# A one-layer decoder on one core: another order of the stages' steps, and cross-attention values from rounded parts in five passes

## The chip, the cores and the metric

One core of one Trainium2 chip runs the whole layer for 16 sequences in one launch. The metric is device time in microseconds (us). The kernel before takes 965.21 us (median of 3 runs, 964.54 to 967.6). About 0.3% is what such a measurement can tell from no change.

## The reference

For each of 16 sequences (256 tokens, width 256): causal self-attention with 16 heads of 16 and a linear position bias, residual, layer norm; cross-attention with 16 heads of 64 over 120 context rows of width 192, residual, layer norm; three 256x256 matrices in a row, a bias and tanh, residual, layer norm. All in float32.

```python
x = _layernorm(x + _L0_attn_ref(x, Wq, Wk, Wv, Wo))            # softmax(q k^T / 4 + bias) v, then Wo
x = _layernorm(x + _L0_xattn_ref(x, ctx_768, Wq, Wk, Wv, Wo, bo))
#   k = context @ Wk;  v = context @ Wv  (192 -> 1024);  softmax(q k^T / 8) v, then Wo + bo
x = _layernorm(x + _L0_ffn_ref(x, weight, aux_weight1, aux_weight2, bias))   # tanh(x W A1 A2 + bias)
```

## The kernel before, in words

The work of one sequence is cut into six stages. X makes q and k of the self-attention (and its rounded inputs), A does the scores, softmax and values of self-attention, R is its output product, residual and norm, B is the cross-attention, S its output product, residual and norm, C the feed-forward part. An iteration i runs stage X of sequence i+2, A of i+1, R and B of i, S and C of i-1 (OFFSET, line 53). Iterations -2 to 1 and the last three are written out; 2 to 13 are a loop.

ORDER (line 50) is one written list of steps, such as `A.n0` or `B.cv0`, and every engine walks the same list, doing its share of each step in that order: TensorE (PE) the products, ScalarE (ACT) the copies, roundings and exponentials, VectorE (DVE) maxima, rests, norms, GpSimd (POOL) rests of rounded values and 1/sqrt. An engine that waits in one step holds up its own later steps. SyncE (SP) issues all DMAs from a list of its own (line 373): for iteration i the store of i-1, the shift row of the softmax, the next context, the next inputs, then q and k written out and read back in stacked form, each behind the one before it.

The steps of the list: `A.n0` to `A.n5` are score blocks whose row maxima DVE takes, `A.mt` turns the maxima, and ACT copies them so that two DMAs can put them in the stacked q as one more row (line 324); `A.s0` to `A.s5` are the scores again, now with shift, which ACT exponentiates; `A.o0`, `A.o1` multiply with the values, and DVE normalises. `B.ck`, `B.cv0`, `B.cv1`, `B.cq0`, `B.cq1` make keys, two halves of the values and the queries of the cross-attention; `B.n0` to `B.n3`, `B.mt`, `B.s0` to `B.s3`, `B.o0` to `B.o3` are as in A; `B.h0` to `B.h3` round the result on ACT and take the rest on POOL for `S.wo`. `R.wo` and `S.wo` are output products followed by the norm's statistics on DVE; `R.xn` and `S.xn` are the normalisation; `B.x1t` and `C.x2t` transpose its result; `C.ff` is the feed-forward product, `C.res` and `C.nrm` its norm; `X.x` rounds the input and `X.qk` makes q and k.

Products come in three forms on PE. Most take each operand as a rounded part and a rest (hi, lo, type fp32r) and add three passes (`product`, line 402). A few take plain float32 (`product_f32`, line 431): `R.wo`, `B.ck` and, here, `B.cv0` and `B.cv1`, whose float32 matmuls the profile records twice each. And the steps use the PE array in three ways: all of it (S, R, C, X.qk, v, ck, cq, cv, mt, the transposes), two halves of 64 rows (A.n, A.s, B.n, B.s), or four strips of 32 columns (A.o, B.o).

PSUM holds two slots of two banks for A, X and R, and two for B, S and C. Steps that need a slot take the two of their pool in turn, in the order of the list; before a step writes, PE waits until the last reader of the step two places earlier in its pool is done (`slot_free`, line 412, and LAST_READER, line 59). So the order decides which reader a step waits for.

Of the kernel before, what the change touches and what calls it, by code (L numbers as in the profile page):

```python
# [24 lines left out]
P = 128  # L25
# [4 lines left out]
H = 16  # L30
# [16 lines left out]

ORDER = ("A.n0 S.wo A.n1 R.wo S.xn A.n2 R.xn B.cv0 C.x2t A.v X.x A.n3 C.ff B.x1t C.res A.n4 B.ck B.cq0 A.n5 "  # L50
         "C.nrm B.cq1 A.mt B.n0 X.qk B.n1 A.s0 B.n2 A.s1 B.n3 A.s2 B.mt B.cv1 B.s0 A.o0 B.s1 A.s3 B.o0 A.s4 "
         "B.s2 B.h0 B.o1 A.s5 B.s3 B.h1 B.o2 B.o3 A.o1 B.h2 B.h3").split()
OFFSET = {"X": 2, "A": 1, "R": 0, "B": 0, "S": -1, "C": -1}
NO_FILL = ("xn", "res", "nrm", "x", "h0", "h1", "h2", "h3")
BY_BANK = ("ck", "cq0", "cq1", "qk")
SLOTS_OF = {"A": "AXR", "B": "BSC"}
FILLS = {k: [s for s in ORDER if s[0] in v and s[2:] not in NO_FILL] for k, v in SLOTS_OF.items()}
# [17 lines left out]
def steps_of(stage, parts=None):  # L75

    steps = [s[2:] for s in ORDER if s[0] == stage]
    if parts is None:
# [11 lines left out]
             [f"{w}{n}" for n in range(2) for w in ("turn", "rec", "den", "even", "odd", "out")],  # L90
    "dve_r": "add stat0 stat1 aggr0 aggr1 norm0 norm1".split(),
    "pool_r": "veps rstd x1b".split(),
    "act_b": steps_of("B", {"ck": "k_hi0 k_hi1", "x1t": "x_hi", "cq0": "q0_bank0 q0", "cq1": "q1_bank0 q1",
                            "cv0": "v0", "cv1": "v1", "mt": "mt",
                            "s0": "e0", "s1": "e1", "s2": "e2", "s3": "e3",
                            **{f"h{n}": f"o_hi{n}" for n in range(4)}}),
    "dve_b": steps_of("B", {"ck": "k_lo0 k_lo1", "x1t": "x_lo", "cq0": "q_lo0_bank0 q_lo0", "cq1": "q_lo1_bank0 q_lo1",
                            **{f"n{n}": f"m{n}" for n in range(4)},
                            **{f"o{n}": f"turn{n} rec{n} den{n} out{n}" for n in range(4)}}),
    "pool_b": [f"o_lo{n}" for n in range(4)],  # L100
    "dve_s": "add stat0 stat1 aggr0 aggr1 norm0 norm1".split(),
    "pool_s": "veps rstd".split(),
    "act_c": "y_hi tanh".split(),
# [2 lines left out]
}  # L106


def build_layer(nc, xT, x, cT, wqT, wkT, wvT, woS, xwq, xwk, xwv, xwo, bo, fwT, fa1, fa2, fb,
                ident_in, mask_in, alibi_in, out):  # L110
    NB = x.shape[0]
    scr = [[nc.dram_tensor(f"scr_{w}_{p}", [D, T], F32).ap() for p in ("hi", "lo")] for w in ("q", "k")]
    with ExitStack() as ctx:
# [16 lines left out]
        def pair(name, shape):  # L130
# [80 lines left out]
        ld_xT, ld_x, ld_c = sem("ld_xT"), sem("ld_x"), sem("ld_c")  # L211
        ld_const = sem("ld_const")
        ld_plain = sem("ld_plain")
        ld_w = [sem(f"ld_w{n}") for n in range(5)]
        ld_alibi, ld_bias, ld_ffn = sem("ld_alibi"), sem("ld_bias"), sem("ld_ffn")
        w_split = sem("w_split")
# [65 lines left out]
        def _(sp):  # L282
# [118 lines left out]
        def _(pe):  # L401
# [129 lines left out]
            def b_(fill, b, again):  # L531
# [1 line left out]
                if fill in NO_FILL:  # L533
                    return
                slot_free("B", fill, b)
                if fill in ("ck", "cv0"):
                    pe.wait_ge(ld_c, 16 * b + 16)
                    if not again:
                        pe.wait_ge(ld_plain, 16 * len(PLAIN))
                if fill == "ck":  # L540
# [4 lines left out]
                            mm.then_inc(sems["pe_b"], 1)  # L545
                elif fill in ("cv0", "cv1"):
                    n = int(fill[2])
                    mm = product_f32(S[0:NK, 0, :], lambda k: c_T[:, k, :],
                                     lambda k: w_xv[:, k, n * 512:(n + 1) * 512], range(KC))
                elif fill == "x1t":  # L550
                    wait(pe, "dve_r", b, "norm1")
                    for t in range(NT):
                        for k in range(KD):
                            mm = nc.tensor.transpose(S[:, 0, k * T + t * P:k * T + (t + 1) * P],
                                                     x1[:, t, k * P:(k + 1) * P], ident)
                elif fill in ("cq0", "cq1"):
                    n = int(fill[2])
                    if n == 0:
                        wait(pe, "act_b", b, "x_hi")
                        wait(pe, "dve_b", b, "x_lo")  # L560
                    for m in range(4):
                        mm = product(S[:, m // 2, (m % 2) * T:(m % 2 + 1) * T],
                                     lambda p, k: w_xq[p][:, k, (4 * n + m) * P:(4 * n + m + 1) * P],
                                     lambda p, k: X1[p][:, k, :], range(KD))
                        if m == 1:
                            mm.then_inc(sems["pe_b"], 1)
                elif fill[0] == "n":
                    n = int(fill[1])

                    half_, t = n // 2, n % 2  # L570
                    if n in (0, 2):
                        wait(pe, "act_b", b, f"q{half_}")
                    for i in range(4):
                        m = 4 * half_ + i
                        for j in range(2):
                            rows = slice(DX * j, DX * j + DX)
                            mm = nc.tensor.matmul(S[:, j, i * NK:(i + 1) * NK], cq[0][rows, m, t * P:(t + 1) * P],  # L577
                                                  ck[0][rows, m, :], start=True, stop=True)
                elif fill == "mt":
                    wait(pe, "dve_b", b, "m3")  # L580
# [100 lines left out]
        def _(act):  # L681
# [132 lines left out]
        def _(dve):  # L814
# [220 lines left out]
        def _(pool):  # L1035
# [106 lines left out]
```

## Time and profile before

| | |
|---|---|
| median of three runs | 965.21 us |
| the profiled execution's own time | 973.47 us |
| its span, first to last instruction | 971.6 us |
| TensorE's mean granted clock in it | 0.948 of 2.4 GHz |
| busy: PE, weight loads (PEld), DVE, ACT, POOL | 90%, 70%, 65%, 37%, 18% |

In the timeline, a line gives start, length, engine, line of the kernel, operation, output and inputs, count, and in brackets the idle time before it with what ended it. A run of equal matmuls is one line. Neighbouring matmuls overlap by the modelled tail of each, so the cost of a step is the distance from its start to the start of the next. Times are from the start of the span.

### The profile page before, as it was taken

Reading aid. Unit: us, or ns where it says so; the run is one execution under the profiler, and the core shown is the slowest. Engines: PE = TensorE matmul, PEld = TensorE weight load, DVE = VectorE, ACT = ScalarE, POOL = GpSimd, SP = SyncE. Lnnn points to the kernel's source line nnn. Section 1 sums busy time; section 2 is a strip of 40 time slices with the busy share of each in tenths; the row PEclk is TensorE's granted clock in tenths of the full one; section 3 lists DMA queues with packets and bytes.
Section 4 is the critical chain, followed back from the end, with each engine's and each line's share of the span. In section 5 each row is a group of like instructions: output and inputs, shape, how many; then the busy total and the mean of one; then the engine's idle time right before and its main releaser. Section 6 shows DMA issues by size and latency. Waiting matters only on the chain.

```text
span 971.6 us, 24029 instructions
## 1 busy us (share of the span) xinstructions
PE 869.9 (90%) x9168; PEld 682.6 (70%) x9168; DVE 632.2 (65%) x1182; ACT 359.3 (37%) x569; POOL 173.8 (18%) x198
## 2 busy tenths in 40 slices
PE   3478999999999999999999999999999999999874
PEld 3357677786868778786868778686868777775744
DVE  6326575676758676776758676775758676675542
ACT  2032424335252524344252524344252524334230
POOL 2001030212213030212213030212213030212111
PEclk9568898999999999999999999999999998998986
DMA  5640210304031220304030210303030210300000
GB/s 183 185 148 20 85 52 25 113 24 125 11 114 31 81 64 19 115 22 123 18 112 25 87 58 28 106 22 123 22 114 20 92 52 30 94 23 6 11 1 11
DMA packets 64304, 63.04 MB, mean 65 GB/s; under 512 B 9016, under 2 KB 60344, under 8 KB 63952
## 3 DMA queue, kind: packets, MB, share of 16 engines
q1 hardware_dynamic: 64272, 62.59, 20.8%
q8 instruction: 23, 0.38, 0.2%
q14 instruction: 9, 0.07, 0.0%
HBM read 41.31 MB, written 20.97 MB: 64 GB/s over the span
## 4 chain that ended last, share of the span: by engine, by line
issue 40%; PE 34%; DVE 14%; POOL 7%; ACT 2%; SPq 2%; DMA 1%; POOLq 0%; DVEq 0%; ACTq 0%
PE ps_B L407 15%; PE ps_B L434 6%; POOL cq_lo L1068 5%; PE ps_A L407 4%; DVE nmax L856 2%; DVE r L818 2%; PE ps_A L481 2%; PE ps_B L612 1%; DVE nmax_x L921 1%; PE ps_A L459 1%; SPq L320 1%; DVE h_f L967 1%; POOL rs L1041 1%; PE ps_B L637 1%; DVE mv L824 1%
## 5 line engine op out<-in xcount | busy, mean ns | idle before, releaser
L856 DVE TENSOR_REDUCE nmax<-ps_A 128x4 f32<-128x1024 f32 (+1 forms) x96 | 116.8, 1219 | 23.9 <-PE ps_A L459 21.6
L1068 POOL TENSOR_TENSOR cq_lo<-x,cq_hi 128x512 fp32r<-128x512 f32 x32 | 40.7, 1273 | 436.8 <-ACT cq_hi L768 436.8
L749 ACT COPY cv<-ps_B 120x512 f32<-120x512 f32 x32 | 18.8, 587 | 204.1 <-PE ps_B L434 204.1
L407 PE MATMUL ps_B<-w_xo_hi,cq_hi 128*128 128x256 f32 x256 | 74.5, 291 | 12.5 <-POOL cq_lo L1068 12.5
L863 DVE STREAM_TRANSPOSE turned<-ps_A 128x512 f32<-128x512 f32 x32 | 22.8, 712 | 95.6 <-PE ps_A L514 95.6
L779 ACT ACTIVATE p_x<-ps_B 120x1024 f32<-120x1024 f32 x64 | 65.5, 1025 | 40.9 <-PE ps_B L597 40.9
L612 PE MATMUL ps_B<-p_x,cv 120*32 120x256 f32 x1024 | 68.1, 383 | 12.1 <-DVE x L940 8.8
L459 PE MATMUL ps_A<-mask_b,ident_b 64*128 64x256 bf16 (+2 forms) x768 | 78.2, 282 | 0.0
L407 PE MATMUL ps_B<-x_hi,w_xq_hi 128*128 128x256 f32 x256 | 74.8, 292 | 0.0
L730 ACT ACTIVATE p_old<-ps_A 128x1024 f32<-128x1024 f32 x64 | 65.4, 1024 | 24.3 <-PE ps_A L459 24.2
L407 PE MATMUL ps_B<-w_xo_hi,cq_lo 128*128 128x256 f32 x256 | 72.7, 284 | 0.0
L407 PE MATMUL ps_B<-w_xo_lo,cq_hi 128*128 128x256 f32 x256 | 72.6, 284 | 0.0
L481 PE MATMUL ps_A<-k_st,q_st 50*128 50x256 f32 (+1 forms) x512 | 55.7, 318 | 18.3 <-DMA k_st<-scr_k_lo 13.0
L407 PE MATMUL ps_B<-x_hi,w_xq_lo 128*128 128x256 f32 x256 | 71.9, 281 | 0.0
L407 PE MATMUL ps_B<-x_lo,w_xq_hi 128*128 128x256 f32 x256 | 71.7, 280 | 0.0
L921 DVE TENSOR_REDUCE nmax_x<-ps_B 128x8 f32<-128x960 f32 x64 | 70.7, 1147 | 1.3 <-PE ps_B L577 1.3
L434 PE MATMUL ps_B<-w_xv,c_T 96*120 96x512 f32 x128 | 70.1, 674 | 0.0
L927 DVE STREAM_TRANSPOSE turned<-ps_B 128x256 f32<-128x256 f32 x64 | 28.5, 446 | 60.5 <-PE ps_B L612 60.5
L481 PEld LDWEIGHTS ps_A<-k_st,q_st 50*128 50x128 f32 x512 | 37.7, 195 | 39.2 <-issue 21.1
L407 PEld LDWEIGHTS ps_B<-w_xo_hi,cq_hi 128*128 128x128 f32 x256 | 49.5, 193 | 18.5 <-POOL cq_lo L1068 11.5
L764 ACT CAST cq_hi<-ps_B 128x512 fp32r<-128x512 f32 x64 | 37.6, 587 | 65.8 <-PE ps_B L407 65.8
L909 DVE TENSOR_TENSOR cq_lo<-ps_B,cq_hi 128x512 fp32r<-128x512 f32 x64 | 44.1, 690 | 27.3 <-ACT cq_hi L764 27.2
(140 smaller groups left out, 2217.5 us busy)
## 6 DMA issues: line engine op xcount, KB each, us to landing
q_st<-scr_q_hi SPq DMA_DIRECT2D x128, 64.0 KB, 2.1
k_st<-scr_k_hi SPq DMA_DIRECT2D x128, 64.0 KB, 2.1
x_T<-in_xT SPq DMA_DIRECT2D x16, 256.0 KB, 2.9
scr_q_hi<-q_hi SPq DMA_DIRECT2D x16, 256.0 KB, 3.1
scr_q_lo<-q_lo SPq DMA_DIRECT2D x16, 256.0 KB, 3.2
scr_k_hi<-k_hi SPq DMA_DIRECT2D x16, 256.0 KB, 3.4
scr_k_lo<-k_lo SPq DMA_DIRECT2D x16, 256.0 KB, 3.5
q_st<-scr_q_lo SPq DMA_DIRECT2D x64, 64.0 KB, 2.1
```

The costliest lines, as they stand in the source:

```text
L407: mm = nc.tensor.matmul(dst, lhs(a, k), rhs(c, k), start=(first and n == 0), stop=(last and n == 3 * len(ks) - 1))
L434: mm = nc.tensor.matmul(dst, lhs(k), rhs(k), start=(first and k == ks[0]), stop=(last and k == ks[-1]))
L459: mm = nc.tensor.matmul(diag, ident_b[rows, part, :], mask_b[rows, which, part, 0:per, sub], start=False, stop=True, skip_group_check=True)
L481: nc.tensor.matmul(S[:, j, i * keys:(i + 1) * keys], q_st[rows, m, qt], k_st[rows, m, 0:keys], start=(i == 0), stop=True, skip_group_check ...
L612: mm = nc.tensor.matmul(dst, wt, p_x[0:NK, n % 2, 2 * (j % 2) + j // 2, :], start=True, stop=True, tile_position=(0, SLOT * j))
L730: nc.scalar.activation(dst, S[:].rearrange("p k c -> p (k c)"), ACT.Exp, scale=HD ** -0.5).then_inc(s, 1)
L764: nc.scalar.copy(cq[0][:, m:m + 2].rearrange("p m c -> p (m c)"), S[:, bank, :]).then_inc(s, 1)
L779: nc.scalar.activation(p_x[0:NK, n % 2].rearrange("p j c -> p (j c)"), S[0:NK].rearrange("p k c -> p (k c)"), ACT.Exp, scale=DX ** -0.5).t ...
L856: nc.vector.tensor_reduce(dst, src, AX.X, ALU.max, negate=True).then_inc(s, 1)
L909: nc.vector.tensor_tensor(lo, S[:, bank, :], hi.bitcast(F32), ALU.subtract).then_inc(s, 1)
L921: nc.vector.tensor_reduce(nmax_x[:, t, 8 * half_:8 * half_ + 8].rearrange("p (i j) -> p j i", j=2), S[:, :, 0:4 * NK].rearrange("p j (i c) ...
L1068: nc.gpsimd.tensor_tensor(lo, o_raw[n % 2][:], hi.bitcast(F32), ALU.subtract).then_inc(sems["pool_b"], 1)
```

## The change

Two things. First, ORDER is another list, so each engine's work, the PSUM slots, and the semaphore counts follow it; SP's own list keeps its order. Second, the values of the cross-attention are made from rounded parts. The context comes a second time, as `c_f`: rows 0 to 127 of its 192, and rows 128 to 191 twice, one above the other. ACT rounds it (new step `B.cs`, `c_hi`), POOL takes the rest (`c_lo`), and the weights are split once, at the start: w_hi and w_lo for rows 0 to 127, and for the other 64 rows a tile whose upper half is hi and lower half lo. Each half of the values is then five fp32r passes of 512 columns. `c_T` stays, for `B.ck`. The raw weights are loaded into `p_x`, after all other setup weights were read from there, ahead of `w_o`.

```diff
-ORDER = ("A.n0 S.wo A.n1 R.wo S.xn A.n2 R.xn B.cv0 C.x2t A.v X.x A.n3 C.ff B.x1t C.res A.n4 B.ck B.cq0 A.n5 "
-         "C.nrm B.cq1 A.mt B.n0 X.qk B.n1 A.s0 B.n2 A.s1 B.n3 A.s2 B.mt B.cv1 B.s0 A.o0 B.s1 A.s3 B.o0 A.s4 "
-         "B.s2 B.h0 B.o1 A.s5 B.s3 B.h1 B.o2 B.o3 A.o1 B.h2 B.h3").split()
+ORDER = ("B.cs A.n0 S.wo R.wo S.xn A.n1 B.cv0 C.x2t R.xn A.v C.ff A.n2 A.n3 X.x C.res B.x1t B.ck A.n4 A.n5 C.nrm B.cq0 "
+         "A.mt B.cq1 B.n0 A.s0 A.s1 B.n1 A.s2 B.n2 B.n3 X.qk B.cv1 B.mt A.o0 B.s0 B.s1 A.s3 B.o0 B.o1 B.h0 A.s4 B.s2 "
+         "B.h1 A.s5 B.s3 B.o2 B.h2 B.o3 A.o1 B.h3").split()
...
                 sp.dma_start(c_T[:], cT[b]).then_inc(ld_c, 16)
+                sp.dma_start(c_f[:], cF[b]).then_inc(ld_c, 16)
...
+            sp.dma_start(xv_raw, xwv.rearrange("p k n -> p (k n)")).then_inc(ld_xv, 16)
             sp.dma_start(PLAIN[0][1][:], PLAIN[0][0]).then_inc(ld_plain, 16)
...
-                    mm = product_f32(S[0:NK, 0, :], lambda k: c_T[:, k, :],
-                                     lambda k: w_xv[:, k, n * 512:(n + 1) * 512], range(KC))
+                    if n == 0:
+                        wait(pe, "pool_b", b, "c_lo")
+                        if not again:
+                            pe.wait_ge(xv_split, 3)
+                    cols = slice(n * 512, (n + 1) * 512)
+                    w_hi, w_lo, w_both = w_xv[0][:, 0, cols], w_xv[1][:, cols], w_xv[0][:, 1, cols]
+                    for i, (c, w) in enumerate(((c_hi[:, 0, :], w_hi), (c_lo[:, 0, :], w_hi), (c_hi[:, 0, :], w_lo),
+                                                (c_hi[:, 1, :], w_both), (c_lo[:, 1, :], w_both))):
+                        mm = nc.tensor.matmul(S[0:NK, 0, :], c, w, start=i == 0, stop=i == 4)
...
+                if fill == "cs":
+                    act.wait_ge(ld_c, 32 * b + 32)
+                    if again:
+                        wait(act, "pe_b", b - 1, "cv1")
+                    nc.scalar.copy(c_hi[:], c_f[:]).then_inc(s, 1)
...
+                if fill == "cs":
+                    wait(pool, "act_b", b, "c_hi")
+                    nc.gpsimd.tensor_tensor(c_lo[:], c_f[:], c_hi[:].bitcast(F32), ALU.subtract).then_inc(sems["pool_b"], 1)
...
+                nc.scalar.copy(w_xv[0][:].rearrange("p k n -> p (k n)"), xv_raw).then_inc(xv_split, 1)
...
+                nc.vector.tensor_tensor(w_xv[0][P // 2:P, 1, :], xv_raw[P // 2:P, H * DX:2 * H * DX],
+                                        w_xv[0][P // 2:P, 1, :].bitcast(F32), ALU.subtract).then_inc(xv_split, 1)
...
+                nc.gpsimd.tensor_tensor(w_xv[1][:], xv_raw[:, 0:H * DX], w_xv[0][:, 0, :].bitcast(F32), ALU.subtract)\
```

## Rows read from the trace of the kernel before

**Rows 1.** Waits of PE, 240 to 784 us: who ended them, us, times, longest.
```profile
PE ps_B L582 <- DVE nmax_x L921: 6.8, 10, 0.7
PE ps_B L407 <- POOL cq_lo L1068: 6.4, 11, 0.6
PE ps_B L612 <- DVE x L940: 5.3, 10, 0.5
PE ps_B L577 <- DVE nmax_x L921: 3.8, 10, 0.4
PE ps_A L481 <- DVE nmax L856: 2.6, 10, 0.3
```

**Rows 2.** Timeline of PE, one iteration from A.s5 to the next S.wo.
```profile
449.89 0.66 PE L501 MATMUL ps_A<-q_st,k_st 51*128 51x128 f32 x8
...
450.55 0.47 PE L592 MATMUL ps_B<-cq_hi,ck_hi 64*120 64x256 f32 x2
...
451.98 1.07 PE L612 MATMUL ps_B<-p_x,cv 120*32 120x256 f32 x16
...
453.30 1.05 PE L612 MATMUL ps_B<-p_x,cv 120*32 120x256 f32 x16
...
457.60 0.39 PE L407 MATMUL ps_B<-w_xo_hi,cq_hi 128*128 128x256 f32 x1 [0.59 <-POOL cq_lo L1068]
457.82 0.28 PE L407 MATMUL ps_B<-w_xo_hi,cq_lo 128*128 128x256 f32 x1
...
463.19 0.28 PE L407 MATMUL ps_B<-w_xo_lo,cq_hi 128*128 128x256 f32 x1
463.40 0.66 PE L481 MATMUL ps_A<-k_st,q_st 50*128 50x128 f32 x8
...
464.33 1.99 PE L434 MATMUL ps_A<-w_o,o_s 128*128 128x256 f32 x8
...
467.20 1.98 PE L434 MATMUL ps_B<-w_xv,c_T 96*120 96x512 f32 x4
469.06 0.66 PE L637 MATMUL ps_B<-ident,x 128*128 128x128 f32 x4
...
512.00 0.39 PE L407 MATMUL ps_B<-w_xo_hi,cq_hi 128*128 128x256 f32 x1 [0.59 <-POOL cq_lo L1068]
```

**Rows 3.** Timeline of ACT: the rounding of B.h2, and two exponentials.
```profile
455.57 0.62 ACT L768 CAST cq_hi<-x 128x512 fp32r<-128x512 f32 x1 [2.08 <-DVE x L940]
...
489.63 2.05 ACT L730 ACTIVATE p_old<-ps_A 128x1024 f32<-128x1024 f32 x2 [0.48 <-PE ps_A L459]
```

**Rows 4.** Timeline of POOL: the rest of B.h2.
```profile
456.27 1.27 POOL L1068 TENSOR_TENSOR cq_lo<-x,cq_hi 128x512 fp32r<-128x512 f32 x1 [1.42 <-ACT cq_hi L768]
```

**Rows 5.** Timeline of DVE: B.o2's turn, then S.wo's, R.wo's and S.xn's first work.
```profile
453.55 0.45 DVE L927 STREAM_TRANSPOSE turned<-ps_B 128x256 f32<-128x256 f32 x1 [1.62 <-PE ps_B L612]
...
463.62 0.69 DVE L818 TENSOR_TENSOR r<-ps_B,x1b 128x512 f32<-128x512 f32 x1 [1.71 <-PE ps_B L407]
...
466.45 0.69 DVE L818 TENSOR_TENSOR r<-ps_A,x_n 128x512 f32<-128x512 f32 x1
...
468.27 0.73 DVE L828 TENSOR_SCALAR x<-r,mv,rs 128x256 f32<-128x256 f32 x2
```

**Rows 6.** Timeline of ACT and PE, iteration 14: the shift row's copy, and A.s0.
```profile
868.89 0.36 ACT L717 CAST shift<-ps_A 16x256 fp32r<-16x256 f32 x1
...
872.01 0.50 PE L501 MATMUL ps_A<-q_st,k_st 51*128 51x256 f32 x4 [1.58 <-DMA q_st<-shift]
```

**Rows 7.** Timeline of PE in iteration 0: A.n1, ahead of R.wo.
```profile
75.03 1.00 PE L481 MATMUL ps_A<-k_st,q_st 50*128 50x128 f32 x8 [2.88 <-DMA k_st<-scr_k_lo]
```

**Rows 8.** Granted clock: page's 40 slices; windows (length, busy of engines, PEclk, DMA share, GB/s).
```profile
PEclk9568898999999999999999999999999998998986
...
817.00:818.00 1.00, 0.72 (x12) 0.72 (x14) 1.00 (x2) 0.97 (x1) 0.00 (x0) 1.00 0.00 0
...
820.00:840.00 20.00, 19.33 (x261) 11.93 (x259) 8.86 (x22) 9.97 (x13) 2.56 (x2) 0.85 0.40 126
```

More of the change, by code:

```diff
@@ L44 @@
 R_ALL = R_MAX + 1
-ORDER = ("A.n0 S.wo A.n1 R.wo S.xn A.n2 R.xn B.cv0 C.x2t A.v X.x A.n3 C.ff B.x1t C.res A.n4 B.ck B.cq0 A.n5 "
-         "C.nrm B.cq1 A.mt B.n0 X.qk B.n1 A.s0 B.n2 A.s1 B.n3 A.s2 B.mt B.cv1 B.s0 A.o0 B.s1 A.s3 B.o0 A.s4 "
-         "B.s2 B.h0 B.o1 A.s5 B.s3 B.h1 B.o2 B.o3 A.o1 B.h2 B.h3").split()
+ORDER = ("B.cs A.n0 S.wo R.wo S.xn A.n1 B.cv0 C.x2t R.xn A.v C.ff A.n2 A.n3 X.x C.res B.x1t B.ck A.n4 A.n5 C.nrm B.cq0 "
+         "A.mt B.cq1 B.n0 A.s0 A.s1 B.n1 A.s2 B.n2 B.n3 X.qk B.cv1 B.mt A.o0 B.s0 B.s1 A.s3 B.o0 B.o1 B.h0 A.s4 B.s2 "
+         "B.h1 A.s5 B.s3 B.o2 B.h2 B.o3 A.o1 B.h3").split()
 OFFSET = {"X": 2, "A": 1, "R": 0, "B": 0, "S": -1, "C": -1}
-NO_FILL = ("xn", "res", "nrm", "x", "h0", "h1", "h2", "h3")
+NO_FILL = ("cs", "xn", "res", "nrm", "x", "h0", "h1", "h2", "h3")
 BY_BANK = ("ck", "cq0", "cq1", "qk")
@@ L92 @@
     "pool_r": "veps rstd x1b".split(),
-    "act_b": steps_of("B", {"ck": "k_hi0 k_hi1", "x1t": "x_hi", "cq0": "q0_bank0 q0", "cq1": "q1_bank0 q1",
+    "act_b": steps_of("B", {"cs": "c_hi", "ck": "k_hi0 k_hi1", "x1t": "x_hi", "cq0": "q0_bank0 q0", "cq1": "q1_bank0 q1",
                             "cv0": "v0", "cv1": "v1", "mt": "mt",
@@ L99 @@
                             **{f"o{n}": f"turn{n} rec{n} den{n} out{n}" for n in range(4)}}),
-    "pool_b": [f"o_lo{n}" for n in range(4)],
+    "pool_b": steps_of("B", {"cs": "c_lo", **{f"h{n}": f"o_lo{n}" for n in range(4)}}),
     "dve_s": "add stat0 stat1 aggr0 aggr1 norm0 norm1".split(),
@@ L106, with build_layer @@
 }
-def build_layer(nc, xT, x, cT, wqT, wkT, wvT, woS, xwq, xwk, xwv, xwo, bo, fwT, fa1, fa2, fb,
+def build_layer(nc, xT, x, cT, cF, wqT, wkT, wvT, woS, xwq, xwk, xwv, xwo, bo, fwT, fa1, fa2, fb,
                 ident_in, mask_in, alibi_in, out):
@@ L135, in build_layer @@
         w_xk = sb("w_xk", [PC, KC, H * DX])
-        w_xv = sb("w_xv", [PC, KC, H * DX])
+        w_xv = [sb("w_xv_hi", [P, KC, H * DX], F32R), sb("w_xv_lo", [P, H * DX], F32R)]
         w_xo = pair("w_xo", [P, MX, D])
@@ L179, in build_layer @@
         c_T = sb("c_T", [PC, KC, NK])
+        c_f = sb("c_f", [P, KC, NK])
+        c_hi = sb("c_hi", [P, KC, NK], F32R)
+        c_lo = sb("c_lo", [P, KC, NK], F32R)
         ck = pair("ck", [P, MX, NK])
@@ L206, in build_layer @@
                        den[:].rearrange("p n c -> p (n c)"), turned[:]]
+        xv_raw = stage[0]
         ffn_stage = [x1, x1b, x2]
@@ L213, in build_layer @@
         ld_plain = sem("ld_plain")
+        ld_xv, xv_split = sem("ld_xv"), sem("xv_split")
         ld_w = [sem(f"ld_w{n}") for n in range(5)]
@@ L246, in wait_apart @@
                 eng.wait_ge(q, v)
-        PLAIN = [(woS, w_o), (xwk, w_xk), (xwv, w_xv)]
+        PLAIN = [(woS, w_o), (xwk, w_xk)]
         WEIGHTS = [(wqT, w_q, stage[0][:, 0:512]), (wkT, w_k, stage[0][:, 512:1024]), (wvT, w_v, stage[0][:, 1024:1536]),
@@ L535, in b_ @@
                 slot_free("B", fill, b)
-                if fill in ("ck", "cv0"):
-                    pe.wait_ge(ld_c, 16 * b + 16)
+                if fill == "ck":
+                    pe.wait_ge(ld_c, 32 * b + 32)
                     if not again:
@@ L734, in b_ @@
                 s = sems["act_b"]
-                if fill == "ck":
+                if fill == "cs":
[3 more added lines that the diff above has]
+                    nc.scalar.copy(c_hi[:], c_f[:]).then_inc(s, 1)
+                elif fill == "ck":
                     wait(act, "pe_b", b, "ck_bank0")
@@ L803, in output_weights @@
             def output_weights():
+                act.wait_ge(ld_xv, 16)
+                nc.scalar.copy(w_xv[0][:].rearrange("p k n -> p (k n)"), xv_raw).then_inc(xv_split, 1)
                 act.wait_ge(ld_w[4], 64)
@@ L1025, in output_weights @@
             def output_weights():
+                dve.wait_ge(xv_split, 1)
+                nc.vector.tensor_tensor(w_xv[0][P // 2:P, 1, :], xv_raw[P // 2:P, H * DX:2 * H * DX],
+                                        w_xv[0][P // 2:P, 1, :].bitcast(F32), ALU.subtract).then_inc(xv_split, 1)
                 for n in range(4):
@@ L1063, in b_ @@
             def b_(fill, b, again):
-                if fill[0] == "h":
+                if fill == "cs":
+                    wait(pool, "act_b", b, "c_hi")
+                    nc.gpsimd.tensor_tensor(c_lo[:], c_f[:], c_hi[:].bitcast(F32), ALU.subtract).then_inc(sems["pool_b"], 1)
+                elif fill[0] == "h":
                     n = int(fill[1])
@@ L1087, in ones_rows, with values_lo @@
                 pool.wait_ge(set_dve, N_SET)
-            run_iterations(pool, {-1: ones_rows}, X=x_step, A=nothing, R=r_, B=b_, S=s_, C=c_)
+            def values_lo():
+                pool.wait_ge(xv_split, 1)
+                nc.gpsimd.tensor_tensor(w_xv[1][:], xv_raw[:, 0:H * DX], w_xv[0][:, 0, :].bitcast(F32), ALU.subtract)\
+                    .then_inc(xv_split, 1)
+            run_iterations(pool, {-1: ones_rows, 0: values_lo}, X=x_step, A=nothing, R=r_, B=b_, S=s_, C=c_)
 def kernel(x, ctx_768, L0_attn_Wq, L0_attn_Wk, L0_attn_Wv, L0_attn_Wo, L0_xattn_Wq, L0_xattn_Wk, L0_xattn_Wv,
@@ L1101, in rows, with halves @@
         return np.ascontiguousarray(w.reshape(-1, p, w.shape[-1]).transpose(1, 0, 2))
+    def halves(w):
+        w = np.asarray(w)
+        return np.ascontiguousarray(np.stack([w[..., :P, :], np.concatenate([w[..., P:, :]] * 2, -2)], -2))
     x = np.ascontiguousarray(x)
@@ L1125 @@
         "cT": np.asarray(ctx_768).transpose(0, 2, 1).reshape(nb, KC, PC, NK).transpose(0, 2, 1, 3),
+        "cF": halves(np.asarray(ctx_768).transpose(0, 2, 1)),
         "wqT": rows(np.asarray(L0_attn_Wq).T), "wkT": rows(np.asarray(L0_attn_Wk).T), "wvT": rows(np.asarray(L0_attn_Wv).T),
         "woS": rows(wo.reshape(-1, D)),
-        "xwq": rows(L0_xattn_Wq), "xwk": rows(L0_xattn_Wk, PC), "xwv": rows(L0_xattn_Wv, PC),
+        "xwq": rows(L0_xattn_Wq), "xwk": rows(L0_xattn_Wk, PC), "xwv": halves(L0_xattn_Wv),
         "xwo": rows(xwo.reshape(-1, D)), "bo": np.asarray(L0_xattn_bo),
```

## The prediction

> **What bounds the kernel now.** I read the page's busy shares first, then PE's waits, then PE's timeline of one iteration. PE is busy nine tenths of the span, far ahead of every other engine, and its waits are small: over 544 us and ten iterations the five kinds of rows 1 are all there is. Per iteration they are 0.68 (B.mt for the last maxima), 0.58 (S.wo for the rests of B.h2, 6.4 / 11), 0.53 (B.o1 for a slot that B.o0's normalisation frees), 0.38 (B.n3 for maxima) and 0.26 (A.n2), together 2.43 us [rows 1]. Two starts of S.wo are 512.00 - 457.60 = 54.40 us apart [rows 2], so about 52 us of each iteration are matmuls one behind the other. There are 13 such full distances, two shorter ones (no X.qk, then no A), a start-up and an end. What shortens or lengthens PE's own chain in an iteration counts 13 times; work of other engines counts only where PE waits for it.
>
> **The values in five passes.** B.cv0 takes 469.06 - 467.20 = 1.86 us [rows 2]. The trace has no fp32r pass of 512 columns. The nearest row is S.wo: 47 passes of 256 columns start between 457.82 and 463.19, 5.37 / 46 = 0.117 us each [rows 2]. So a pass of 512 costs at most 0.234, and at least 512 columns at 2.4 GHz, 0.213. I take the middle, 0.224. B.cv0 has 1.86 - 8 x 0.213 = 0.15 us that is not streaming, which I keep: 5 x 0.224 + 0.15 = 1.27. Saved: 0.59 per half, **1.18 us** per iteration (1.08 to 1.28).
>
> What this adds elsewhere lies beside PE. The rounding of c_f is 240 columns where B.h2's is 512 and 0.62 us on ACT [rows 3], so some 0.3 us (0.2 to 0.6); the rest on POOL some 0.6 (0.5 to 1.27, the 512-column row [rows 4]). Both come first in the iteration and B.cv0 needs them after A.n0, S.wo, R.wo and A.n1, some 9 us later. c_f itself was loaded an iteration earlier. If that cover were gone the price would be their 0.9 us. On POOL, c_lo stands ahead of S.wo's 1/sqrt, which is wanted only after S.wo's 5.8 us.
>
> **Fewer changes of PE's form.** From S.wo's last pass to A.n1's first is 463.40 - 463.19 = 0.21 us, where passes of one form follow at 0.117 [rows 2]: going from the whole array to 64-row halves costs 0.09. The old list changes form (whole array, halves, strips) 24 times per iteration; the new one, with R.wo behind S.wo, A.n2 with A.n3, A.n4 with A.n5, the maxima blocks together, B.s0, B.s1 and A.s3 together, B.o0 with B.o1, 15 times. 9 x 0.093 = **0.84 us** saved. The other kinds of change are not in these rows; from nothing (0) to the tail of a pass, 0.28 - 0.117 = 0.16 us [rows 2], that is 1.5 us.
>
> The Trainium skill's page TensorEngine Tiling (Array Packing), section Tiling Modes, says that a change of tiling mode drains TensorE. If a drain cost the whole modelled tail it would be 9 x 0.16 = 1.47 us in place of 0.84 and the sum some 8 us lower; the 0.09 us of the row is less than a tail, so I go by the row.
>
> **The waits that go.** With X.qk (24 passes) and B.cv1 between B.n3 and B.mt, the last maxima are ready; B.n3's and A.n2's maxima have other work in between as well; B.o1 now takes the slot that B.s1's exponential frees. I take all **2.43 us** away and then ask what is late in the new list.
>
> **The waits that come.** Five places, walked with rows 2 to 6.
> 1. C.x2t. Before, it started at 469.06, just as S.xn's norm ended (468.27 + 0.73 = 469.00) [rows 5]. Now, counted from S.wo's same last pass at 463.19, R.wo follows at 463.31 and gives its result at 465.3 (1.99 long) [rows 2]. DVE does S.wo's statistics from 463.62 for 1.82 us (as 466.45 to 468.27), then R.wo's, 1.82, to 467.25, then S.xn, 0.73, to 468.0 [rows 5]. PE has R.wo (1.9), A.n1 (464.33 - 463.40 = 0.93) and the shorter B.cv0 (1.27) to do: it is at C.x2t at 467.4. Wait **0.6** (0 to 0.9). C.ff then stands close behind its roundings, **0.1**.
> 2. A.s0. The shift row needs 872.01 - 869.25 = 2.76 us from the end of its copy [rows 6]. X.qk used to lie between; now only B.cq1 (24 passes, 2.8) and B.n0 (under 0.66). The copy (0.36) stands on ACT behind B.cq0's last rounding (0.62): 3.7 us against 3.4. Wait **0.3** (0 to 1).
> 3. A.s2 writes where A.s0 was, so waits for an exponential of 1.02 us (2.05 / 2) [rows 3], with A.s1 and B.n1 in between: **0.2** (0 to 0.6).
> 4. B.s2 and B.s3 take the slots of B.o0 and B.o1. From B.o2's start to the end of its normalisation is 455.57 - 451.98 = 3.6 us, and one normalisation is 2.0 us of DVE (455.57 - 453.55) [rows 2, 3, 5]. With B.o0 at 0, PE has B.o0 and B.o1 (453.30 - 451.98 = 1.32 each) and A.s4 (at most A.s5's 0.66) to do, to 3.3: B.s2 waits **0.3**. It ends at 4.7, A.s5 at 5.4, and B.s3 needs B.o1's at 5.5: **0.1**. Together 0 to 1.
> 5. B.o3 needs B.s3's exponential, and ACT's list behind B.o0's end (3.6) reads h0, A.s4, B.s2, h1, A.s5, B.s3: two roundings and four exponentials, 2 x 0.55 + 4 x 0.95 with their overlap, to 8.5. PE is at B.o3 at 6.6 + 1.3 = 7.9: wait **0.6** (0 to 1.2). This wait stands for the one of S.wo: the rest of B.h2 ends 5.6 us after B.o2's start (456.27 + 1.27 - 451.98) [rows 2, 4], and PE now needs 1.3 + 0.6 + 1.3 + 1.4 + 1.0 up to S.wo.
>
> Sum: 2.2 us (0 to 4.7). On SP, the context's second transfer is one more issue behind B.cv1's end, ahead of writing and reading the stacked q and k; B.cv1 itself comes earlier, ahead of B.mt. PE waited for none of these DMAs in ten iterations [rows 1], so I put it at nothing; with that cover gone it would be like A.n1 in iteration 0, up to 2.88 us each time [rows 7]. C.nrm stays ahead of the shift row, so the store does not hold it up.
>
> **Sum.** Per iteration -2.43 - 1.18 - 0.84 + 2.2 = -2.25 us, 54.40 to 52.15. Times 13: -29. The two shorter iterations keep the values' 1.18 and some of the rest, about 1.5 each: -3.
>
> The clock: it is at half speed in parts of the start and the end, and in slices 5 to 8 and after 820 us inside the loop [rows 8]. There PE had run B.n2, B.n3 and A.s2 with its waits (busy 0.72 from 817 us on), and then the clock was at 1.2 GHz; the stretch from 820 to 840 us was granted 0.85, that is 3.0 us lost [rows 8]. The new list has fewer waits in that place. I count one such fall less: -3 (0 to -7).
>
> Start-up: splitting the values' weights is four roundings' worth on ACT (2.5 us), two of 1.27 on POOL and some 1.4 on DVE [rows 3 to 5]; A.s0 of iteration -1 stands bare before its shift row (2.76); in return R.wo goes ahead of A.n1, which waited 2.88 for its data [rows 7]. I put this at 0 (-3 to +3). The end, from the last S.wo on, has the same steps.
>
> The profiled execution took 973.47 us by its own time (span 971.6): 973.5 - 35 = 938.5. The median is 8.3 us below that execution, so the forecast for the median is **930 us**.
>
> **Rivals.**
> - Shorter still: changes of form cost a whole tail (1.47) and the new waits are 1.8. That is 1.0 us more per iteration: 930 - 13 = 917. For it: the second pass after a change starts 0.22 after the first, not 0.117 (457.60, 457.82) [rows 2]. Against: so it does in S.wo after a wait. Chance 0.18.
> - The waits only move: ACT's list in place 5 and DVE's in place 1 run later than walked, 3.5 us in all: 930 + 17 = 947. For it: both lists have no gap in my walk. Chance 0.19.
> - It doesn't do what it says: an fp32r pass of 512 columns costs what a float32 record does, 1.86 / 4 = 0.46 with its start. Five are 2.3, so 0.44 more per half and not 0.59 less: +2.1 per iteration, 957. Against: 256 columns at 0.117 [rows 2]. Chance 0.05.
> - Slower: the clock falls in every iteration. The new list has short waits close together in B.n0 to B.n3 and from B.o0 to B.o3, where only narrow products run; the old one fell after such a stretch [rows 8]. At 3.0 us each, 13 falls are 39: 930 + 39 = 969. It decides from 12 falls on. Against: slices 9 to 33, with such a stretch in each iteration, show none [rows 8]. Chance 0.08. The Trainium skill's TensorE: Matmul & The Clock Gate, "Why this matters for your kernels", warns that gaps between bursts send the clock back to half; here no gap before the fall was longer than 0.7 us, so this trace shows that busy narrow stretches do it too.
>
> **Numbers.** Forecast 0.50, rivals 0.18, 0.19, 0.05, 0.08. The forecast's own range, from half the waits' span and the passes' bounds, is 920 to 940. The range goes to 912 and 950, which takes in most of the first two rivals. Faster by over 0.3% (what a measurement can tell): 0.90; within it 0.03; slower 0.07.
>
> **What would show it.** S.wo's starts 52.2 us apart. B.cv0 and B.cv1 at 1.27 us, with five records each. PE's waits: B.mt's and S.wo's gone, C.x2t for DVE's norm 0.6 and B.o3 for an exponential 0.6 in every iteration. No fall of the clock between iterations 2 and 12. The forecast is wrong if the distance is above 53.3 or below 51.2; wrong in its reason if the distance holds but the two named waits are absent.

## The result, and the profile after

The changed kernel takes 915.6 us (median of 4 runs, 914.1 to 917.75); the kernel before took 966.4 beside it (964.54 to 971.36). The ratio is 0.944 [0.940, 0.948]: faster by 50.8 us where the forecast had 35. The 915.6 lies outside the forecast's own 920 to 940 and inside the wider 912 to 950. The profiled execution took 914.1 us, its span is 912.3.

The page after: the first busy line of part 1, and the clock's slices (PEclk, in tenths of full speed).

```profile
PE 825.4 (90%) x9200; PEld 686.4 (75%) x9200; DVE 637.5 (70%) x1183; ACT 359.6 (39%) x586; POOL 187.1 (21%) x215
...
PEclk9567999999999999999999999999999999999976
```

PE's share is what it was, so the kernel is still bound by its chain. The 8s that stood in slices 5 to 8 and behind 820 us [rows 8] are gone.

Waits of PE after, 223 to 738 us, ten iterations (same columns as [rows 1]):

```profile
PE ps_B L627 <- ACT p_x L799: 5.0, 10, 0.5
PE ps_B L652 <- DVE x L850: 4.3, 10, 0.4
PE ps_A L508 <- ACT p_old L745: 3.1, 10, 0.3
PE ps_A L508 <- DMA q_st<-shift: 2.0, 10, 0.2
```

None of the five waits of [rows 1] is left. The four new ones are B.o3, C.x2t, A.s2 and A.s0, together 1.44 us per iteration.

Timeline of PE after, one iteration from S.wo (482.98) to the next (534.36), to be laid beside [rows 2]:

```profile
473.59 0.50 PE L508 MATMUL ps_A<-q_st,k_st 51*128 51x256 f32 x4
473.94 0.34 PE L466 MATMUL ps_A<-mask_b,ident_b 64*128 64x128 bf16 x4
474.38 0.38 PE L607 MATMUL ps_B<-cq_hi,ck_hi 64*120 64x256 f32 x2
...
482.98 0.39 PE L414 MATMUL ps_B<-w_xo_hi,cq_hi 128*128 128x256 f32 x1
...
488.65 0.28 PE L414 MATMUL ps_B<-w_xo_lo,cq_hi 128*128 128x256 f32 x1
488.77 1.89 PE L441 MATMUL ps_A<-w_o,o_s 128*128 128x256 f32 x8
...
491.52 0.49 PE L564 MATMUL ps_B<-w_xv_hi,c_hi 128*120 128x512 f32 x1
491.86 0.39 PE L564 MATMUL ps_B<-w_xv_hi,c_lo 128*120 128x512 f32 x1
492.09 0.40 PE L564 MATMUL ps_B<-w_xv_lo,c_hi 128*120 128x512 f32 x1
492.32 0.40 PE L564 MATMUL ps_B<-w_xv_hi,c_hi 128*120 128x512 f32 x1
492.56 0.40 PE L564 MATMUL ps_B<-w_xv_hi,c_lo 128*120 128x512 f32 x1
493.39 0.66 PE L652 MATMUL ps_B<-ident,x 128*128 128x128 f32 x4 [0.43 <-DVE x L850]
...
516.82 0.39 PE L564 MATMUL ps_B<-w_xv_hi,c_hi 128*120 128x512 f32 x1
...
517.99 0.38 PE L597 MATMUL ps_B<-ident,nmax_x 128*16 128x128 f32 x2
...
527.56 0.38 PE L607 MATMUL ps_B<-cq_hi,ck_hi 64*120 64x256 f32 x2
...
528.69 1.07 PE L627 MATMUL ps_B<-p_x,cv 120*32 120x256 f32 x16
...
534.36 0.39 PE L414 MATMUL ps_B<-w_xo_hi,cq_hi 128*128 128x256 f32 x1
```

The distance of S.wo's starts is 534.36 - 482.98 = 51.38 us (51.37 over the steady iterations), where it was 54.40 [rows 2]. R.wo follows S.wo 0.12 us after the last pass's start, as one pass follows another. The passes of 512 columns stand 0.233 us apart (491.86 to 492.56); B.cv1 with them takes 517.99 - 516.82 = 1.17.

Where the profile's 59.3 us went (span 971.6 to 912.3):

| part | before | after | difference | forecast |
|---|---|---|---|---|
| up to the first S.wo | 128.1 | 123.7 | -4.4 | 0 |
| 13 full distances | 13 x 54.40 and two falls of the clock | 13 x 51.37 | -39.4, and -6.7 with the two falls | -29, and -3 |
| two shorter distances | 104.8 | 98.3 | -6.5 | -3 |
| from the last S.wo on | 25.3 | 23.0 | -2.3 | 0 |

(The two falls made two of the distances before 57.36 and 57.61, 6.2 us over 54.40; the other 0.5 of the 6.7 are the first and the last distance after, a little under 51.37.)

### The profile page after: what moved, and what is told of

Its sections match the earlier page's. It is cut to its first block, busy times and chain, and to the rows that moved or that the text cites. A ratio compares the mean times of both kernels' runs of the same rounds, so it can differ in the third digit from the quotient of the medians.

```text
span 912.3 us, 24220 instructions
## 1 busy us (share of the span) xinstructions
PE 825.4 (90%) x9200; PEld 686.4 (75%) x9200; DVE 637.5 (70%) x1183; ACT 359.6 (39%) x586; POOL 187.1 (21%) x215
## 4 chain that ended last, share of the span: by engine, by line
PE 55%; DVE 20%; issue 9%; ACT 7%; SPq 3%; DMA 3%; DVEq 1%; POOL 0%; ACTq 0%; POOLq 0%
PE ps_B L414 17%; PE ps_A L414 8%; PE ps_B L627 5%; DVE nmax L878 5%; DVE r L840 3%; PE ps_A L517 3%; PE ps_B L607 3%; ACT p_old L745 3%; PE ps_A L508 3%; DMA q_st<-shift 3%; PE ps_B L564 2%; PE ps_A L466 2%; ACT p_x L799 2%; PE ps_B L441 2%; PE ps_A L488 2%
## 5 line engine op out<-in xcount | busy, mean ns | idle before, releaser
L878 DVE TENSOR_REDUCE nmax<-ps_A 128x4 f32<-128x1024 f32 (+1 forms) x96 | 114.1, 1216 | 19.4 <-PE ps_A L466 17.0
L508 PE MATMUL ps_A<-q_st,k_st 51*128 51x128 f32 (+1 forms) x512 | 50.5, 301 | 14.0 <-DMA q_st<-shift 6.8
L441 PE MATMUL ps_B<-c_T,w_xk 96*128 96x120 f32 x512 | 59.8, 275 | 0.3 <-DVE h_f L989 0.3
L441 PEld LDWEIGHTS ps_B<-c_T,w_xk 96*128 96x128 f32 x512 | 58.4, 192 | 0.6 <-DVE h_f L989 0.6
```

Of the source, the lines that this page charges most:

```text
L441: mm = nc.tensor.matmul(dst, lhs(k), rhs(k), start=(first and k == ks[0]), stop=(last and k == ks[-1]))
L508: nc.tensor.matmul(S[:, j, i * nq:(i + 1) * nq], k_st[rows, m, keys], q_st[rows, m, qs], start=(i == 0), stop=True, skip_group_check=True)
L878: nc.vector.tensor_reduce(dst, src, AX.X, ALU.max, negate=True).then_inc(s, 1)
```

## The experiments

Times are medians, the ratio is to the kernel before on the same chip (969 to 971 us there). "Distance" is that of S.wo's starts in the steady iterations of the profile.

**The order alone.** The new list without B.cs, and the values as float32 products from `c_T`, as before; in the cut it is set against the changed kernel.

```diff
-ORDER = ("B.cs A.n0 S.wo R.wo ...
+ORDER = ("A.n0 S.wo R.wo ...
-                    for i, (c, w) in enumerate(((c_hi[:, 0, :], w_hi), ...
+                    mm = product_f32(S[0:NK, 0, :], lambda k: c_T[:, k, :], ...
```

> The new list of steps with the old float32 values (no B.cs, no five passes). Distance of two S.wo starts: 54.40 before, 51.37 with the whole change. Theory (the order brings most of it, and the shorter B.cv0 is partly lost to waiting for S.xn's norm): the wait at C.x2t (0.44) is gone because B.cv0 is long again, so 51.37 + 0.53 (B.cv1) + 0.09 = 52.0, time about 926 us. Rival (the two parts simply add): 51.37 + 1.07 = 52.4, about 932 us. Rival (the gain is the five passes): 53.3 or more, above 945 us.

Measured: 921.79 us (919.37 to 924.05), ratio 0.949 [0.944, 0.954], distance 51.86. Waits of PE, 223 to 738 us:

```profile
PE ps_B L612 <- ACT p_x L779: 5.0, 10, 0.5
PE ps_A L501 <- ACT p_old L730: 3.1, 10, 0.3
PE ps_A L501 <- DMA q_st<-shift: 0.2, 1, 0.2
```

The distance is the theory's 52.0 rather than the 52.4 of adding the parts. C.x2t doesn't wait here: the longer B.cv0 covers DVE's norm. So in the new list only 51.86 - 51.37 = 0.49 us of an iteration are the five passes' doing; the order gives the other 2.54.

**The five passes alone.** The changed kernel with the old list, B.cs ahead of it.

```diff
-ORDER = ("B.cs A.n0 S.wo R.wo S.xn A.n1 B.cv0 C.x2t R.xn ...
+ORDER = ("B.cs A.n0 S.wo A.n1 R.wo S.xn A.n2 R.xn B.cv0 C.x2t ...
```

> The five passes alone, in the old list with B.cs put first. Theory: there C.x2t already starts as S.xn's norm ends (469.06 against 469.00), so what B.cv0 saves becomes a wait at C.x2t and only B.cv1's 0.53 stays: distance 53.9, time about 957 us. Rival (the saving of both halves stays): 53.3, about 949 us.

Measured: 963.12 us (961.75 to 968.69), ratio 0.993 [0.989, 0.996]. The distance alternates, 53.86 and 55.36. Its new wait is C.x2t's; then its clock (windows as in [rows 8]), after B.n0 to B.n3 of one iteration, and in the same place of the one before:

```profile
PE ps_B L652 <- DVE x L850: 4.4, 10, 0.4
```

```profile
540.00:542.00 2.00, 1.62 (x26) 1.27 (x26) 2.00 (x3) 1.99 (x2) 0.00 (x0) 1.00 0.00 0
542.00:544.00 2.00, 1.32 (x15) 0.86 (x14) 1.38 (x2) 1.02 (x1) 0.00 (x0) 0.86 0.00 0
544.00:546.00 2.00, 2.00 (x6) 1.09 (x4) 0.00 (x0) 0.72 (x2) 0.00 (x0) 0.50 0.00 0
546.00:548.00 2.00, 2.00 (x25) 1.63 (x28) 0.00 (x0) 0.90 (x2) 0.00 (x0) 0.78 0.24 51
...
486.00:494.00 8.00, 6.94 (x99) 4.98 (x97) 3.76 (x5) 5.40 (x7) 0.00 (x0) 1.00 0.18 32
```

PE waited in B.n3 and B.mt, ran at 1.2 GHz (0.50) in the values that follow, and came back; each fall costs 55.36 - 53.86 = 1.5 us. Without a fall the passes save 54.40 - 53.86 = 0.54 in an iteration of the old list, as the theory had it. In this execution the falls take back 0.75 on the mean, which is more. But it was the slowest of the seven, at 968.69 us: five of the others took 961.75 to 964.47, at a mean granted clock of 0.947 to 0.952 where this one had 0.943. At 1.5 us each that is some three to five falls fewer (an estimate), so the fall in every second iteration holds for the profiled execution and not for all of them.

**What a change of form costs.** Two kernels from the changed one, each with eight added matmuls in S.wo, into PSUM columns that nobody reads: on half the rows of the array, or on all of them.

```diff
...
+                                if k1 % 2 == 0:
+                                    nc.tensor.matmul(S[:, t, D:D + P], o_x[0][0:64, k1, 0:P], w_xo[0][0:64, k1, 0:P],
+                                                     start=False, stop=True, skip_group_check=True)
```

(The second has 0:128 in place of 0:64.)

> The changed kernel with 8 extra matmuls per iteration in S.wo, each of 64 rows by 128 columns between whole-array passes: 16 changes of form more. They write PSUM columns that nothing reads. To be read against e4_whole, which adds the same matmuls on 128 rows and no change of form. Theory (a change of form drains the array, 0.16 us each): 16 x 0.16 = 2.6 us per iteration more than e4_whole, 41 us in all. Prediction's price (0.093): 1.5 us, 24 us. Rival (form costs nothing): 0.

> The control to e3_halves: 8 extra matmuls of 128 rows by 128 columns per iteration inside S.wo, no change of form. All theories: 8 x 0.06 to 0.12 = 0.5 to 0.9 us per iteration, 8 to 15 us over the changed kernel.

Measured: halves 974.95 us (973.07 to 981.82), ratio 1.006 [1.003, 1.009], distance 54.98; whole 928.29 us (927.76 to 929.39), ratio 0.957 [0.953, 0.961], distance 52.26. The columns and the instructions are the same, so 16 changes of form cost 54.98 - 52.26 = 2.72 us, where the theory had 2.6: **0.17 us each**, for changes between the whole array and 64 rows. (Changes to and from the strips were not tried in this way.) In the timeline of PE, halves first, then whole:

```profile
460.83 0.28 PE L414 MATMUL ps_B<-w_xo_lo,cq_hi 128*128 128x256 f32 x1
461.04 0.33 PE L645 MATMUL ps_B<-w_xo_hi,cq_hi 64*128 64x128 f32 x1
461.30 0.39 PE L414 MATMUL ps_B<-w_xo_hi,cq_hi 128*128 128x256 f32 x1
461.52 0.28 PE L414 MATMUL ps_B<-w_xo_hi,cq_lo 128*128 128x256 f32 x1
461.64 0.28 PE L414 MATMUL ps_B<-w_xo_lo,cq_hi 128*128 128x256 f32 x1
```

```profile
490.34 0.28 PE L414 MATMUL ps_B<-w_xo_lo,cq_hi 128*128 128x256 f32 x1
490.46 0.22 PE L645 MATMUL ps_B<-w_xo_hi,cq_hi 128*128 128x128 f32 x1
490.52 0.33 PE L414 MATMUL ps_B<-w_xo_hi,cq_hi 128*128 128x256 f32 x1
490.69 0.28 PE L414 MATMUL ps_B<-w_xo_hi,cq_lo 128*128 128x256 f32 x1
490.81 0.28 PE L414 MATMUL ps_B<-w_xo_lo,cq_hi 128*128 128x256 f32 x1
```

From one `w_xo_lo` pass to the next it is 0.81 us with two changes and 0.47 with none. Of the 0.34, 0.09 lies ahead of the first pass in the new form (the gap that the prediction priced), 0.20 ahead of the first one back, and 0.05 ahead of the second one back.

**B.o3's wait.** In the list, B.h1's rounding goes behind B.s3, so that ACT does B.s3's exponential earlier.

```diff
-         "B.h1 A.s5 B.s3 B.o2 B.h2 B.o3 A.o1 B.h3").split()
+         "A.s5 B.s3 B.h1 B.o2 B.h2 B.o3 A.o1 B.h3").split()
```

> The changed kernel with B.h1 behind B.s3 in the list, so that ACT rounds B.o1's result after the exponentials of A.s5 and B.s3. Theory (B.o3 waits 0.50 us for B.s3's exponential because B.h1's rounding of 0.55 stands ahead of it on ACT): that wait goes, distance 51.37 to 50.9, 916 to about 908 us. Rival (the wait only moves, to S.wo for the rest of B.h2 or to B.o3's normalisation for B.h1's rest): 51.3 to 51.4, within 2 us of the changed kernel.

Measured: 914.62 us (912.57 to 918.46), ratio 0.944 [0.941, 0.947], distance 51.30. Waits of PE, 223 to 738 us, the first two:

```profile
PE ps_B L652 <- DVE x L850: 4.3, 10, 0.4
PE ps_B L414 <- POOL cq_lo L1096: 3.5, 9, 0.4
```

B.o3's wait is gone, and S.wo waits 0.39 for POOL's rest again: the time that PE spent waiting in B.o3 had been covering it. Nothing is won.

**C.x2t's wait.** B.cv1 goes from ahead of B.mt to right behind B.cv0, ahead of C.x2t; the next context is loaded once B.ck has read this one.

```diff
-... A.n1 B.cv0 C.x2t R.xn ... B.n3 X.qk B.cv1 B.mt ...
+... A.n1 B.cv0 B.cv1 C.x2t R.xn ... B.n3 X.qk B.mt ...
-                    wait(sp, "pe_b", b - 1, "cv1")
+                    wait(sp, "pe_b", b - 1, "ck")
```

> The changed kernel with B.cv1 right behind B.cv0 (the context's load then waits for B.ck, its last reader). Theory: PE works where it waited 0.44 us for S.xn's norm, and X.qk alone covers the maxima that B.mt needs: distance 51.37 to 50.9, about 909 us. Rival (B.mt waits for the last maxima without B.cv1 in front, or C.ff for its roundings): no gain, 914 to 918 us.

Measured: 907.11 us (905.66 to 908.93), ratio 0.936 [0.933, 0.939], distance 50.75. Waits of PE, 223 to 738 us, all of them:

```profile
PE ps_B L627 <- ACT p_x L799: 5.0, 10, 0.5
PE ps_A L508 <- ACT p_old L745: 3.1, 10, 0.3
PE ps_A L508 <- DMA q_st<-shift: 2.0, 10, 0.2
```

The 0.43 is gone, X.qk alone is enough ahead of B.mt, and the distance falls by 0.62. The other 0.19 is no change of form: both lists have 15. Most of it is more of the same wait. In the timeline of PE in this kernel, B.cv0's first pass and B.cv1's:

```profile
486.88 0.49 PE L564 MATMUL ps_B<-w_xv_hi,c_hi 128*120 128x512 f32 x1
...
488.15 0.40 PE L564 MATMUL ps_B<-w_xv_hi,c_hi 128*120 128x512 f32 x1
```

B.cv0 takes 488.15 - 486.88 = 1.27 us where nothing waits behind it. In the changed kernel C.x2t started 493.39 - 491.52 = 1.87 behind B.cv0's start, so it waited 0.60; the recorded idle of 0.43 begins only where the last pass is modelled to end. With the next kernel this is the fastest version, some 8 us under the changed kernel.

**Both.** The two edits together.

> Both moves of e5_h1 and e6_cv1. Theory (two waits in different places): they add, 51.37 to 50.4, about 902 us. Rival (one uncovers the other's wait): no better than the better of the two, 908 us.

Measured: 907.11 us (905.12 to 907.6), ratio 0.935 [0.933, 0.938], distance 50.69; S.wo's wait for POOL is there again (4.3 us in 11). So B.o3's wait is worth nothing as long as the rest of B.h2 ends where it does.

**The falls of the clock.** The five passes in the old list, but with the new list's middle (A.n5 behind B.ck, X.qk and B.cv1 between B.n3 and B.mt).

```diff
-... B.ck B.cq0 A.n5 C.nrm B.cq1 A.mt B.n0 X.qk B.n1 A.s0 B.n2 A.s1 B.n3 A.s2 B.mt B.cv1 B.s0 A.o0 ...
+... B.ck A.n5 C.nrm B.cq0 A.mt B.cq1 B.n0 A.s0 A.s1 B.n1 A.s2 B.n2 B.n3 X.qk B.cv1 B.mt B.s0 A.o0 ...
```

> e2_values (five passes in the old list) with one stretch of the list as in the changed kernel: the maxima blocks together, X.qk and B.cv1 between B.n3 and B.mt, B.n0's neighbours as there. In e2_values the clock fell in every second iteration, right after this stretch with its waits for maxima (0.38 and 0.68). Theory (that stretch causes the falls): none between iterations 2 and 12, all distances equal, about 53.85 - 1.06 (waits) + 0.5 (A.s0, A.s2 as in the changed kernel) - 2 x 0.17 (two changes of form fewer) = 53.0 us; time 940 to 946 us. Rival (the falls come from the denser PE or from elsewhere): falls stay, distances alternate, mean above 53.6.

Measured: 954.64 us (954.23 to 956.09), ratio 0.985 [0.981, 0.989]. Its longest wait, and its clock over ten iterations:

```profile
PE ps_B L605 <- ACT shift_x L790: 9.7, 9, 1.1
```

```profile
223.00:738.00 515.00, 483.15 (x5486) 397.26 (x5481) 367.70 (x694) 210.38 (x343) 111.97 (x128) 1.00 0.23 67
```

All distances are 53.87: no fall in iterations 2 to 12, as expected. But the distance was to be 53.0. B.s0 now stands right behind B.mt and waits 1.08 us for the shift's copy; in the changed kernel A.o0 lies between them. The stretch with fewer changes and no B.n waits paid for that, and the miss was mine: the list was mixed in a way neither kernel has.

**Two changes fewer in the kernel before.** A.n4 and A.n5 side by side behind B.ck, nothing else.

```diff
-... B.x1t C.res A.n4 B.ck B.cq0 A.n5 C.nrm B.cq1 A.mt ...
+... B.x1t C.res B.ck A.n4 A.n5 C.nrm B.cq0 B.cq1 A.mt ...
```

> The kernel before with A.n4 and A.n5 put side by side behind B.ck: two changes of form fewer per iteration, the same waits otherwise. Theory (0.17 us a change, from e3_halves against e4_whole): 54.40 - 0.34 = 54.06 us. Price of the prediction (0.093): 54.21. Rival (form costs nothing in place): 54.40. The time moves by 5 us at most, so the distances decide.

Measured: 976.62 us (972.77 to 981.81), ratio 1.007 [1.004, 1.010], distance 54.77. A wait that wasn't there:

```profile
PE ps_B L432 <- DVE h_f L965: 4.0, 9, 0.4
```

B.ck comes earlier without A.n4 ahead of it and waits 0.44 for C.ff's addition on DVE. A.n4 and A.n5 together got shorter by 0.14 and the B.cq by 0.17, but B.ck, which now borders a half-array step, took 0.17 more and the transposes ahead of it 0.07: start to start and without the recorded idle, the six steps take 11.24 us in place of 11.31. So two changes fewer show 0.07 us here and not 0.34; the recorded idle can leave out more, as at C.x2t (0.17). As a test of the price it is inconclusive.

## Why the prediction was wrong

The mechanism held. PE's own chain is what got shorter; the five waits went, and B.o3's and C.x2t's came, each in every iteration, with 0.5 and 0.43 for the named 0.6. No fall stands between iterations 2 and 12. But the distance is 51.37 and not 52.15, and the step that failed is **the price of a change of form**: "going from the whole array to 64-row halves costs 0.09". It was taken for all nine changes at 0.093, and the pair of S.wo kernels has 0.17. The prediction named up to 1.5 us for this term, but its range of 920 to 940 was built "from half the waits' span and the passes' bounds" alone: with 0.66 more in 13 iterations, 8.6 us, its lower end would have been 911. Per iteration:

| term | forecast | measured | shown by |
|---|---|---|---|
| old waits gone | -2.43 | -2.43 | recorded idle; waits after: none of the five |
| values | -1.18 | -1.07 | steps before and after, start to start: 3.67, 2.60 |
| 9 changes of form | -0.84 | -1.53 | 9 x 0.17, the price from the pair of S.wo kernels |
| new waits | +2.2 | +1.89 | 1.44 recorded, 0.45 read from gaps |
| sum | -2.25 | -3.14 | distance: -3.03 |

By this table 0.69 of the missing 0.78 us is that one term, 9 us over 13 iterations of the 14.4 that the forecast was off. That share is an upper one. The waits in the table are recorded idle, and that leaves out part of a wait, before and after. One wait before it leaves out whole: B.s3 took 451.98 - 450.55 = 1.43 us to B.o2's start [rows 2], and after the change, with the same steps around it, 528.69 - 527.56 = 1.13; B.o2 waited some 0.3 there, and the prediction's list of waits that go does not have it. With it the terms add up to 0.41 more than the distance, and the distance leaves 1.1 us for the nine changes. So in place they are worth 1.1 to 1.5 us, 0.12 to 0.17 each. Both are above the forecast's 0.84, so the step stands; how the missing 0.78 divides between it and the waits is not settled.

The row was right and read too narrowly: it held only the gap ahead of the first pass in the new form, with 64-row passes on the far side. The way back costs more. In the pair of S.wo kernels 0.20 stands ahead of the first whole-array pass and 0.05 behind it. In the kernel before part of it is the 0.22 us from the first whole-array pass to the second, which the prediction quoted from S.wo (457.60 to 457.82 [rows 2]) and set aside, because it follows a wait there. The same timeline has it without a wait, in C.ff behind A.n3:

```profile
471.70 0.38 PE L407 MATMUL ps_B<-w_f_hi,x_hi 128*128 128x256 f32 x1
471.92 0.28 PE L407 MATMUL ps_B<-w_f_hi,x_lo 128*128 128x256 f32 x1
```

The rival "shorter still", at 917 with a whole tail per change (1.47) and new waits of 1.8, came closest, and it had 0.18. That it lies within 1.4 us of the 915.6 is in part luck: its iteration would be 51.15 where 51.37 was measured, 2.9 us too short in 13, and the two shorter iterations, at -6.5 for -3, made up for it. The Trainium skill's page TensorEngine Tiling (Array Packing), section Tiling Modes, says that a change of mode drains TensorE; the 0.17 us here agrees with a drain of about one modelled tail (0.16), and against that measurement my reason for setting the rule aside does not stand.

The smaller terms:
- **Values.** A pass is 0.233, at the upper bound; the new form is 1.17 in B.cv1, and 1.27, as forecast, in B.cv0 where no wait follows. In the new list they are worth less than they save: 0.49 us of distance, because C.x2t then waits.
- **New waits.** By recorded idle, C.x2t 0.43 for 0.6 (0.60 from start to start), A.s0 0.2 for 0.3, A.s2 0.3 for 0.2, B.o3 0.5 for 0.6. B.s2's and B.s3's have no entry among the waits. Timeline of DVE after, B.o0's normalisation:

```profile
473.64 0.69 DVE L962 TENSOR_TENSOR x<-ps_B,den 128x512 f32<-128x512 f32 x1
```

It ends at 474.33 and B.s2 starts at 474.38, 0.79 us behind A.s4's start where the kernel before took 0.44 for the same. The wait is there, some 0.35 us, but A.s4's and the mask's modelled ends cover it. B.s3's, read in the same way, is 0.1. Forecast 0.3 and 0.1.
- **B.o3.** The timeline of ACT after has B.s3's exponential end at 479.16, and B.o3 starts at 479.31:

```profile
476.71 0.62 ACT L788 CAST cq_hi<-h_f 128x512 fp32r<-128x512 f32 x1
477.22 1.04 ACT L745 ACTIVATE p_new<-ps_A 128x1024 f32<-128x1024 f32 x1
478.13 1.03 ACT L799 ACTIVATE p_x<-ps_B 120x1024 f32<-120x1024 f32 x1
```

ACT's list is what the prediction walked. That this wait stands in for S.wo's is shown by moving B.h1: one goes and the other comes.
- **The clock.** The profile of before had four falls behind the start-up (near 106, 164, 820 and 875 us, in iterations 0, 1, 13 and 14); the new list has none from 86 to 867 us, and one behind that (0.65 over 866 to 872). I had counted one less; two in the full distances alone were 6.2 us, and the one of iteration 0 is part of the 4.4 ahead of the first S.wo. Between iterations 2 and 12 the kernel before had no fall either, so that sign rules out only the slower rival. The execution profiled before lay 7 to 8 us over its median, the one after 1.5 under, so part of this is that execution's and not the kernel's.
- **Start and end.** Start-up was put at nothing, and up to the first B.ck it is (87.3 before, 88.1 after). The end is 2.3 shorter with the same steps, at a granted clock of 0.71 in place of 0.64:

```profile
889.00:912.00 23.00, 9.90 (x64) 9.09 (x64) 6.27 (x16) 1.82 (x3) 3.31 (x6) 0.71 0.04 12
```

What stays open: why the clock fell in every second iteration with the five passes in the old list, in the execution profiled, and in none with the new middle. The prediction's "busy narrow stretches do it too" says more than its row shows: the kernel before had the same stretch, with the same waits, in iterations 2 to 12 and no fall there. The mixed list of that experiment waits more in an iteration (3.2 us against 2.8, with a longest one of 1.1 against 0.7), so neither the sum nor the longest wait decides it alone; one thing that differs is that it has no waits in B.n3 and B.mt. The Trainium skill's TensorE: Matmul & The Clock Gate, "Why this matters for your kernels", names gaps between bursts; no gap here was over 1.1 us, and the longer ones came without a fall.

## What to carry over

Where PE's chain is the bound, count its changes of form as work: here each cost as much as one to one and a half 256-column passes, and grouping steps of one form gave a third to a half of what the whole change won in an iteration. Read a price that straddles a boundary from start to start over several passes on both sides, not from the one gap at it, and take the span that you name for a term into the range. Read waits from start to start too: recorded idle before a matmul begins where the one ahead is modelled to end. A shorter step pulls forward what follows it: look at what the next step needs (C.x2t's norm), and put other work of the same form there.

## What the runs showed of the hardware

- A change between whole array and 64 rows costs 0.17 us on the mean of both ways, in the pair of S.wo kernels: of the 0.34 there and back, 0.09 lies ahead of the 64-row pass, 0.20 ahead of the first pass back and 0.05 behind that.
- An fp32r pass of 512 columns takes 0.233 us, twice that of 256 (0.117).
- The modelled ends of matmuls hid waits of up to 0.35 us: B.s2 waits in every iteration, and no view of waits lists it. Only a comparison of starts shows it. C.x2t's recorded 0.43 was 0.60 in the same way.
- With the five passes in the old list the clock went to 1.2 GHz behind a stretch of narrow products with waits of 0.4 and 0.7 us, in every second iteration of the execution profiled, at 1.5 us each.
